# Transformer layers on one core: the loop over sequences laid out as straight code

## The chip, the cores and the metric

The kernel runs on one core of a Trainium2 chip. The metric is the device time of one execution in microseconds. A core has five engines that run their own instruction streams and meet at semaphores: TensorE (PE), VectorE (DVE), ScalarE (ACT), GpSimd (POOL) and SyncE (SP), which here only issues DMAs.

## The reference

The input is x of shape 8 x 512 x 128. Two residual parts follow each other:

```
x = x + mixer(layernorm(x))        # 16 heads of 8 channels, state size 64, gated, then a 128 x 128 product
x = x + two_layers(layernorm(x))   # the part that the change touches
```

`two_layers` runs this twice, with weights of its own each time:

```
h = shift_token(x)                       # half of the channels from the token before
q, k, v = split(h @ wqkv)                # 8 heads of 64
q, k = rotary_xpos(l2norm(q) * qs, l2norm(k) * ks)
o = local_attention(q, k, v)             # windows of 64, each with the window before, softmax
x = x + o @ wo
h = layernorm(shift_token(x)) * lg + lb
a, g = split(h @ w1 + b1)                # 341 each
x = x + (a * gelu(g)) @ w2 + b2
```

## The kernel before, in words

The program has two phases. `mixer_phase` (up to line 790) computes the mixer for the NB = 8 sequences one after the other; `over_sequences` writes the body for sequence 0 straight, the bodies 1 to 6 as a loop of one body (line 222, six iterations, five jumps back) and the body for 7 straight. `layers_phase` computes the two layers (DEPTH = 2). All activations stay in SBUF: `X1` holds tokens on the partitions, `XT` the transposed form.

In the layers the unit of work is `body(l, s, odd)`: layer l, sequence s, in four token tiles of 128 (t = 0 to 3). It is a software pipeline. Tile t of sequence s is projected to q, k and v (L1022, three products of split fp32 parts each), while the tile one back is transposed (L1140) and gets its scores (L1176, L1184), the tile two back has its probabilities transposed (L1148) and multiplied with v (L1163), and the tile three back has its output transposed (L1128). Feed-forward steps of the one or two sequences before are placed in the gaps by a fixed table of slots (L1035 to L1064, and L1022 again with `f_h2n_part`). So one body holds work of up to three sequences, and bodies follow each other without a barrier. The order on each engine is written by hand and equal in all bodies.

Every engine calls its own `body` through `over_layers` (line 949), so each has a loop of its own. In each layer the bodies s = 0 and 1 are written straight, then comes a loop of two bodies (s and s + 1, since the buffers of `hT_parts` alternate by `odd`), with s = 2 and s = 4 as its two iterations, and then s = 6 and 7 straight. `after(l, s)` places work on the weights behind the first two bodies of a layer. Behind the last layer two bodies run the pipeline empty.

Waits go by counts that grow over the whole program. The helper `has` (line 914) waits for `(l * NB + s + 1) * n + k`. Where s is a number of the program that is a constant; where s is the loop's register, register instructions compute it ahead of the wait, and `bass.ds(s * T, T)` takes its address from a register too. VectorE's L1406 comes once in every body, at t = 2: it makes the second part of the next sequence's shifted tokens.

Of the kernel before, what the change touches and what calls it, by code (L numbers as in the profile page):

```python
# [31 lines left out]
NB, T, D = 8, 512, 128  # L32
# [765 lines left out]
def layers_phase(nc, wf, consts, X1, XT, given, out):  # L798


    with ExitStack() as ctx:
# [147 lines left out]
        def over_layers(eng, body, after=lambda l, s: None):  # L949


            for l in range(DEPTH):
                for s in (0, 1):
                    body(l, s, s)
                    after(l, s)
                with eng.Fori(2, NB - 2, 2) as s:
                    body(l, s, 0)
                    body(l, s + 1, 1)
                body(l, NB - 2, 0)
                body(l, NB - 1, 1)  # L960
            for s in (NB, NB + 1):
                body(DEPTH - 1, s, s % 2)

# [5 lines left out]
        @block.sync  # L969
        def _(sp):  # L970
            sp.dma_start(tab[:, :, :, :].rearrange("p a t d -> p (a t d)"), consts[:, C_TAB:C_ONES]).then_inc(tab_loaded, 16)
            for l in range(1, DEPTH):
                sp.dma_start(w[l][:, :], wf[l]).then_inc(w_loaded, 16)
            credit(sp, "sp")

            def body(l, s, odd):

                for t in range(NT):
                    now = tile_back(l, s, t, 0)
                    if now:  # L980
                        G, u = now
                        has(sp, v_done, G, u + 1)
                        has(sp, pv_full, G, 2 * u - 6)
                        sp.dma_start(V_prev[WIN:P, u, :, :], V_here[0:WIN, u, :, :]).then_inc(shift_done[u][0], 16)
                        if u < NT - 1:
                            has(sp, pv_full, G, 2 * u - 4)
                            sp.dma_start(V_prev[0:WIN, u + 1, :, :], V_here[WIN:P, u, :, :]).then_inc(shift_done[u][0], 16)
                G = seq_back(l, s, 2)
                if G and G[0] == DEPTH - 1:
                    has(sp, out_done, G)  # L990
                    sp.dma_start(out[bass.ds(G[1], 1)].rearrange("a (t p) d -> p (a t) d", p=P),
                                 X1[:, bass.ds(G[1] * NT, NT), :]).then_inc(s_out, 16)

            over_layers(sp, body)

            sp.wait_ge(s_out, 16 * NB)

        @block.tensor
        def _(pe):
# [80 lines left out]
            def body(l, s, odd):  # L1080
                two, one = seq_back(l, s, 2), seq_back(l, s, 1)
                for t in range(NT):
# [83 lines left out]
                    if b1:  # L1166
# [12 lines left out]
                        for p in range(4):  # L1179
                            for e in range(2):  # L1180
                                r = slice(e * DH, (e + 1) * DH)
                                for win in range(2):
# [4 lines left out]
                                    if p == 3:  # L1187
                                        mm.then_inc(sim_full[0], 1)

            over_layers(pe, body, after)  # L1190

        @block.scalar
        def _(act):
# [62 lines left out]
            def body(l, s, odd):  # L1256
                for t in range(NT):
# [62 lines left out]
                    f_slot(l, s, t, "C", half)  # L1320

            over_layers(act, body, after)

        @block.gpsimd
# [335 lines left out]
```

## Time and profile before

| what | value |
|---|---|
| median of 3 runs | 1078.01 us |
| lowest, highest | 1074.71, 1079.4 us |
| the profiled execution's own time | 1074.18 us |
| its span in the profile | 1072.3 us |
| granted TensorE clock, mean | 0.96 of full speed |
| TensorE matmuls busy | 971.7 us (91%) |
| VectorE, ScalarE, GpSimd busy | 827.1, 700.4, 635.8 us |

The span is that of one execution under the profiler; its own time lies 1.88 us above it. Times of the rows are microseconds from the start of the span, unless marked ns. A clock of 1.00 is 2.4 GHz, 0.50 is 1.2 GHz. The mixer fills the span up to about 340 us, the layers the rest; layer 0 runs up to about 684 us.

### The profile page before, as it was taken

The page shows a single profiled execution, that of the slowest core. Times are in us where ns is not written, and L with a number is a line of the kernel's source. Part 1 is how long each engine was busy: PE and PEld are TensorE (multiplying, and loading weights), DVE is VectorE, ACT ScalarE, POOL GpSimd, SP SyncE. Part 2 cuts the span into 40 slices and gives each one's busy share as a digit, 9 for nine tenths or more (in the row PEclk, how much of TensorE's full clock was granted, in tenths as well). Part 3 has the DMA queues.
Part 4 walks back from the last instruction along what each step waited for, and adds up shares of the span by engine and source line. Part 5 has one row for each costly group of instructions (what it writes and reads, how often), then busy time and mean ns, then how long its engine had stood idle before and what let it go on. Part 6 is the DMA issues. An engine that isn't in the chain of part 4 may idle for free.

```text
span 1072.3 us, 30139 instructions
## 1 busy us (share of the span) xinstructions
PE 971.7 (91%) x10976; PEld 712.9 (66%) x10976; DVE 827.1 (77%) x1612; ACT 700.4 (65%) x1219; POOL 635.8 (59%) x504
## 2 busy tenths in 40 slices
PE   5989899899994779999899999999999899999985
PEld 2666666665663567677677777777777677777753
DVE  3577767877665688888688888888889788888852
ACT  5676677677561367776657867767767577677652
POOL 1432532542541688687676877777778668777620
PEclk9999989999997799999899999999999999999997
DMA  3300000000002110101101101101011011011100
GB/s 117 119 5 6 0 4 4 1 3 4 2 4 81 31 27 16 32 17 26 23 16 31 27 17 31 25 18 32 17 26 39 24 29 36 16 42 27 26 11 20
DMA packets 20988, 27.62 MB, mean 26 GB/s; under 512 B 3276, under 2 KB 13068, under 8 KB 20492
## 3 DMA queue, kind: packets, MB, share of 16 engines
q1 hardware_dynamic: 20876, 26.08, 9.7%
q8 instruction: 76, 1.25, 0.5%
q14 instruction: 36, 0.29, 0.1%
HBM read 8.28 MB, written 2.10 MB: 10 GB/s over the span
## 4 chain that ended last, share of the span: by engine, by line
PE 36%; POOL 12%; issue 10%; DVE 8%; ACT 3%; POOLq 0%; DVEq 0%; ACTq 0%
PE f_bank L1022 14%; POOL f_rnorm L1364 5%; PE f_bank L1163 5%; PE f_bank L1184 4%; PE f_bank L1064 4%; POOL f_rot L1368 3%; PE f_bank L1148 2%; POOL f_rot L1356 2%; PE f_bank L1140 2%; DVE f_hT_part L1406 2%; PE f_bank L1050 2%; DVE f_ssq L1494 2%; PE f_bank L1176 1%; POOL f_rstd L1342 1%; ACT f_sq L1264 1%
## 5 line engine op out<-in xcount | busy, mean ns | idle before, releaser
L1356 POOL TENSOR_TENSOR f_rot<-f_rot,f_by_sin 128x512 f32<-128x512 f32 x128 | 169.0, 1325 | 129.6 <-DVE f_by_sin L1487 129.4
L602 POOL TENSOR_SCALAR_AFFINE_SELECT m_AG<-m_AG 128x512 f32<-128x512 f32 x128 | 96.5, 776 | 176.4 <-DVE m_AG L764 176.4
L1364 POOL TENSOR_TENSOR f_rnorm<-f_ssq_c,f_half_neg 128x16 f32<-128x16 f32 x64 | 187.5, 2930 | 5.4
L1022 PE MATMUL f_bank<-f_wqkv_part,f_hT_part 128*128 128x512 f32 x576 | 172.7, 438 | 10.9 <-issue 10.9
L1022 PEld LDWEIGHTS f_bank<-f_wqkv_part,f_hT_part 128*128 128x128 f32 x576 | 107.4, 195 | 54.5 <-issue 35.7
L1368 POOL TENSOR_TENSOR f_rot<-f_rot,f_rnorm 128x1024 f32<-128x1024 f32 x64 | 121.8, 1903 | 9.2
L764 DVE TENSOR_TENSOR m_AG<-m_G,m_decay 128x512 f32<-128x512 f32 x128 | 82.4, 685 | 56.0 <-PE m_G L432 43.9
L1484 DVE TENSOR_TENSOR f_rot<-f_bank,f_cos_t 128x512 f32<-128x512 f32 x128 | 87.7, 685 | 32.4 <-ACT f_sq L1264 29.9
L1536 DVE TENSOR_REDUCE f_top<-f_bank 128x4 f32<-128x512 f32 x128 | 87.8, 686 | 25.3 <-PE f_bank L1184 25.2
L1264 ACT ACTIVATE f_sq<-f_bank 128x512 f32<-128x512 f32 x128 | 75.8, 592 | 39.2 <-PE f_bank L1022 35.0
L1277 ACT ACTIVATE f_V_here<-f_bank 128x512 f32<-128x512 f32 x64 | 38.3, 599 | 90.9 <-PE f_bank L1022 90.9
L1538 DVE TENSOR_TENSOR f_less<-f_bank,f_top 128x512 f32<-128x512 f32 x128 | 88.5, 692 | 4.4
L432 PE MATMUL m_G<-m_CT,m_BT 64*128 64x128 f32 x1024 | 80.0, 299 | 10.0 <-DVE m_AG L764 9.7
L1022 PE MATMUL f_bank<-f_h2n_part,f_w1s_part 128*128 128x512 f32 (+1 forms) x288 | 84.0, 420 | 3.4 <-DVE f_b1s L1417 1.8
L432 PEld LDWEIGHTS m_G<-m_CT,m_BT 64*128 64x128 f32 x1024 | 67.9, 200 | 27.3 <-issue 26.6
L1163 PEld LDWEIGHTS f_bank<-f_V_prev,f_PT 128*64 128x64 f32 x1024 | 65.0, 138 | 29.2 <-issue 26.8
L1271 ACT ACTIVATE f_probs<-f_less 128x512 f32<-128x512 f32 x128 | 80.3, 627 | 5.6 <-DVE f_less L1538 4.6
L1494 DVE TENSOR_REDUCE f_ssq<-f_sq 128x8 f32<-128x512 f32 x128 | 81.5, 679 | 0.5
L1140 PE MATMUL f_bank<-const,f_rot 128*128 128x128 f32 x512 | 69.2, 279 | 12.9 <-POOL f_rot L1368 12.7
L1297 ACT ACTIVATE f_PT<-f_bank 128x512 f32<-128x512 f32 x128 | 77.9, 610 | 3.0 <-PE f_bank L1148 2.4
L1148 PE MATMUL f_bank<-const,f_probs 128*128 128x128 f32 x512 | 71.2, 278 | 6.6 <-ACT f_probs L1271 6.6
L1163 PE MATMUL f_bank<-f_V_prev,f_PT 128*64 128x65 f32 x1024 | 74.4, 225 | 2.3 <-ACT f_PT L1297 1.9
(160 smaller groups left out, 2240.8 us busy)
## 6 DMA issues: line engine op xcount, KB each, us to landing
f_V_prev<-f_V_here SPq DMA_DIRECT2D x112, 130.0 KB, 2.2
f_w<-wf SPq DMA_DIRECT2D x2, 1557.0 KB, 7.0
X<-x SPq DMA_DIRECT2D x8, 256.0 KB, 2.9
out<-X SPq DMA_DIRECT2D x8, 256.0 KB, 3.3
m_w_whole<-wm SPq DMA_DIRECT2D x1, 1096.0 KB, 6.3
const<-consts SPq DMA_DIRECT2D x1, 816.0 KB, 5.0
m_of_i<-m_cum_parts SPq DMA_DIRECT2D x48, 8.0 KB
m_of_j<-m_cum_parts SPq DMA_DIRECT2D x48, 8.0 KB
```

The source lines that it names most:

```text
L432: mm = pe.matmul(psG[e][:, cols], BT[r, p, cols], CT[r, p, cols], start=True, stop=True)
L602: pool.affine_select(ag, ag, pattern=[[0, NT], [1, P]], compare_op=ALU.is_ge, fill=0.0, base=0, channel_multiplier=-1).then_inc(causal_don ...
L1022: mm = pe.matmul(out, stationary(a), moving(b), start=(i == 0), stop=(i == 2))
L1140: mm = pe.transpose(bank[:, p * P:(p + 1) * P], rot[:, u % 2, at:at + P], ident)
L1148: mm = pe.transpose(psS[e][:, p * P:(p + 1) * P], probs[:, e * 4 + p, :], ident)
L1163: mm = pe.matmul(psV[e][r, p * (DH + 1):(p + 1) * (DH + 1)], PT[:, e * 4 + p, r], V[:, u, 2 * p + e, :], start=True, stop=True)
L1356: pool.tensor_tensor(rot[:, u % 2, part], rot[:, u % 2, part], by_sin[:, part], ALU.add).then_inc(rot_done[0], 1)
L1364: pool.tensor_tensor(rnorm[:, :], ssq_c[:, :], half_neg[:, :], ALU.pow).then_inc(rnorm_done[0], 1)
L1368: pool.tensor_tensor(heads, heads, rnorm[:, :].unsqueeze(2).broadcast_to([P, 2 * HEADS, DH]), ALU.mult).then_inc(unit_done[0], 1)
L1494: dve.tensor_reduce(ssq[:, i * HEADS:(i + 1) * HEADS], sq[:, i, :].rearrange("p (h d) -> p h d", d=DH), AX.X, ALU.add).then_inc(ssq_done[0 ...
L1536: dve.tensor_reduce(top[:, h], scores, AX.X, ALU.max).then_inc(top_done[0], 1)
L1538: dve.tensor_tensor(less[:, h, :], scores, top[:, h].unsqueeze(2).broadcast_to([P, 4, P]), ALU.subtract).then_inc(less_done[0], 1)
```

## The change

The loop in `over_layers` goes. All eight bodies of a layer are written one after the other on every engine. s is a number in all of them, so the waits compare with constants and addresses are fixed; `odd` is s % 2, as it was. `after(l, s)` is now called for every s, and does something only for s = 0 and 1, as before. The mixer's loop stays.

```diff
             for l in range(DEPTH):
-                for s in (0, 1):
-                    body(l, s, s)
+                for s in range(NB):
+                    body(l, s, s % 2)
                     after(l, s)
-                with eng.Fori(2, NB - 2, 2) as s:
-                    body(l, s, 0)
-                    body(l, s + 1, 1)
-                body(l, NB - 2, 0)
-                body(l, NB - 1, 1)
             for s in (NB, NB + 1):
                 body(DEPTH - 1, s, s % 2)
```

## Rows read from the trace of the kernel before

**Rows 1.** The page, part 1: busy time of each engine, share, instructions.

```profile
PE 971.7 (91%) x10976; PEld 712.9 (66%) x10976; DVE 827.1 (77%) x1612; ACT 700.4 (65%) x1219; POOL 635.8 (59%) x504
```

**Rows 2.** The page, part 2: the span in 40 slices of 26.8 us, in tenths.

```profile
PE   5989899899994779999899999999999899999985
...
PEclk9999989999997799999899999999999999999997
```

**Rows 3.** Chain that ended last, layers: start us, length us, what.

```profile
497.32 1.67 DVE f_hT_part L1406
...
512.62 4.19 issue
...
545.10 1.67 DVE f_hT_part L1406
...
586.46 1.67 DVE f_hT_part L1406
...
669.01 1.67 DVE f_hT_part L1406
...
751.68 1.67 DVE f_hT_part L1406
...
835.04 1.67 DVE f_hT_part L1406
...
850.80 3.84 issue
...
924.18 1.67 DVE f_hT_part L1406
```

**Rows 4.** Instructions of L956: durations ns min/median/max, first and last start us.

```profile
L956 PEldq COMPARE_BRANCH  x4: 83/2085/4438, 511.9 to 939.3; - x4
...
L956 DVEq COMPARE_BRANCH  x4: 50/59/74, 514.9 to 942.2; - x4
...
L956 PEldq COMPARE_BRANCH  x1: 4087/4087/4087, 850.1 to 850.1; - x1
```

**Rows 5.** Instructions of L222, the mixer's loop, TensorE's queue.

```profile
L222 PEldq COMPARE_BRANCH  x6: 76/208/240, 91.4 to 287.8; - x6
```

**Rows 6.** DMA by queue (packets, MB, share): 100 to 290, 601.4 to 684.05, 512 to 530.

```profile
q1 hardware_dynamic: 848, 0.44, 1.0%
...
q8 instruction: 8, 0.13, 0.7%
...
q8 instruction: 3, 0.05, 1.5%
```

**Rows 7.** Chain at the first jump, in body 5, at the second jump.

```profile
516.80 4.20 PE f_bank L1022 x9
...
527.90 2.27 PE f_bank L1022 x9
...
560.40 2.28 PE f_bank L1022 x9
...
569.25 2.28 PE f_bank L1022 x9
...
854.64 3.06 PE f_bank L1022 x9
...
865.12 2.29 PE f_bank L1022 x9
```

**Rows 8.** Windows: us, busy PE, PEld, DVE, ACT, POOL (x), PEclk, DMA share, GB/s.

```profile
516.80:521.00 4.20, 4.20 (x10) 3.23 (x11) 0.41 (x1) 1.71 (x3) 0.00 (x0) 0.50 0.16 34
...
601.40:642.70 41.30, 40.67 (x446) 30.84 (x442) 36.28 (x76) 29.71 (x52) 31.81 (x22) 1.00 0.11 25
```

**Rows 9.** Waits of matmuls, 601.4 to 684.05: total us, times, longest; the longest row.

```profile
PE f_bank L1148 <- ACT f_probs L1271: 0.7, 2, 0.3
```

**Rows 10.** Instructions of L914, TensorE's queue, whole span: durations ns.

```profile
L914 PEldq ALU_OP  x194: 32/32/36, 425.9 to 934.7; - x194
...
L914 PEldq FUSED_REGOPS  x52: 37/37/42, 425.8 to 923.5; - x52
```

## The prediction

> **What bounds the kernel now.** The page's first part names TensorE: its matmuls are busy 971.7 of 1072.3 us, 91%; the next engine has 77% [rows 1]. The slices say where [rows 2]: nearly every slice of the layers reads 9 for PE, that is 90% or more, and so does the line of its clock. So in the layers nothing is to be gained on VectorE, ScalarE or GpSimd unless TensorE waits for it. The question for this change is what one body costs, and what a body costs that ends with a jump back.
>
> The chain of work that ended last answers it. One instruction that comes once in each body is L1406, and the distances of its starts are the length of a body [rows 3]. In layer 0: 545.10 to 586.46 is 41.36 us, and 669.01 to 751.68 is two bodies in 82.67, 41.33 each. Against that, 497.32 to 545.10 is 47.78. In layer 1: 751.68 to 835.04 is two bodies in 83.36, 41.68 each, and 835.04 to 924.18 is two in 89.14. So one body in each layer is some 6 us too long, and in both the chain has a piece "issue", 4.19 us at 512.62 and 3.84 us at 850.80: TensorE stood idle for nothing that a semaphore shows.
>
> The rows of line 956 say what it was [rows 4]. The loop has two iterations in each layer (s = 2 and s = 4), so each engine runs its compare-and-branch twice a layer: once taken, once not. On TensorE's queue the one at 511.9 took 4438 ns and the one at 850.1 took 4087 ns. The two that are not taken, the last of them at 939.3, took 83 ns each (the least is 83, and a median of 2085 lies between 83 and 4087). Of the other engines VectorE has the longest, 74 ns. So the price of the loop sits on one engine, and it is the engine that bounds the kernel.
>
> Is it the jump or something else of that place? The mixer's loop has five jumps back on TensorE, and there the median is 208 ns and the longest 240 [rows 5]. The DMA view tells the two loops apart. Between 100 and 290 us, while the mixer loops, no instruction packet moves at all; the queues show hardware_dynamic alone [rows 6]. In the layers instruction packets move all the time: 8 of q8 in the two bodies between 601.4 and 684.05, and 3 of q8 between 512 and 530, beside the stall [rows 6]. I read that as: the mixer's body stays where the engine can reach it, the two-body loop of the layers does not, and a jump back in it must wait for code.
>
> **The change, part by part.** It removes the jump at the end of s = 3 in each layer, the test at the end of s = 5, and the register arithmetic that s as a register needs. It lays s = 2 to 5 out straight. No operation, wait, tile or order changes.
>
> Removed, the two taken jumps. For each I compare the chain from the end of the L1184 group to the start of the second L1022 group, with and without the jump [rows 3, 7]. That start in body 5 is 560.40, where no idle time stands ahead of it. With it: 512.62 to 527.90, 15.28 us. Without it (body 5): 560.40 to 569.25, 8.85 us. The difference is 6.43 us. It splits into 4.19 us of idle time, 4.20 - 2.28 = 1.92 us for the same nine L1022 matmuls, and 0.32 us in the groups behind them. The last two are the clock: it reads 1.00 in bodies that have no jump, and 0.50 in the stretch 516.8 to 521.0 right after the engine had stood still [rows 8]. The second jump: 850.80 to 865.12 is 14.32 us, 5.47 more than 8.85: 3.84 idle, 3.06 - 2.28 = 0.78 for the nine matmuls, 0.85 in the groups behind [rows 3, 7]. Together 6.43 + 5.47 = 11.9 us. By the body lengths of [rows 3] it is (47.78 - 41.33) + (89.14 - 83.36) = 6.45 + 5.78 = 12.2 us. I take 12.0. All of it is on the path, since TensorE is busy 40.7 of 41.3 us in a body without a jump, VectorE 36.3 and GpSimd 31.8 [rows 8]: time that they are given at the jump they have no use for.
>
> Does a new wait take its place? What would be late next is seen in a body without a jump: there no wait of matmuls for another engine in two whole bodies adds up to more than 0.7 us [rows 9]. Those waits are inside the 41.33 already.
>
> The jumps of the other four engines: at most 0.074 us each [rows 4], ahead of a time in which these engines wait for TensorE. Worth nothing in the sum.
>
> Removed, the register work. In the bodies of the loop TensorE's queue runs 194 + 52 register instructions of 32 and 37 ns at L914, the wait helper [rows 10]: 31 in each of eight bodies, 1.0 us a body. If they lay on the path, 194 x 32 + 52 x 37 ns = 8.1 us more would be gained. They don't: a body inside the loop takes 41.36 us, a straight one 41.33 [rows 3]. At the most 0.03 x 8 = 0.2 us. The work that hides them is the array itself, which is 98% busy there. I take 0. The cover would only be gone where the array waits for the queue.
>
> Added, straight code in place of a second pass. Code is fetched in either form: 3 packets of q8 between 512 and 530, inside the loop, and 8 in two straight bodies [rows 6]. What the other engines fetch more is of that kind too. No row shows what a straight run of four more bodies costs, so I bound it: from the nearest rows, below by nothing (straight bodies are as long as looped ones), above by one wait of the size of the jump's, 6.4 us, in each layer (more than one is rival 4). I take nothing, because from s = 6 of layer 0 to s = 1 of layer 1 four bodies in a row are straight already, and L1406 goes through them at 41.33 us a body [rows 3].
>
> Of the Trainium skill one rule speaks against the gain. The row first: the taken jumps at L956 took 4438 and 4087 ns [rows 4]. Advanced Engine Details and Errata, Control Flow Timing, gives about 108 ns for a compare-and-branch; by it the loops would cost 0.4 us in four executions on TensorE and the time would stay. The trace agrees with it only where a branch isn't taken (83 ns). Runtime: NRT & Kernel Launch, Instruction fetch mechanics, says that a taken branch whose target isn't among the loaded blocks must wait for a fetch; with that rule the trace agrees, and it parts the mixer's jumps from these.
>
> **Sum.** The profiled execution took 1074.18 us, 1.88 us more than its span. 1074.18 - 12.0 = 1062.2 for one like it. It was 3.8 us below the median of the runs shown, 1078.01, and just below the lowest of them, 1074.71. On the scale of the median: 1078.0 - 12.0 = 1066.0 us, 1.1% faster.
>
> **Rivals.**
> 1. The idle time goes, the clock's dips stay (they would come where TensorE next rests). Gain 4.19 + 3.84 = 8.0, time 1070.0. For it: the clock also drops elsewhere in the kernel, to 7 in the 13th and 14th slice [rows 2]. Against: those drops lie at the change of phase, and in the layers the clock reads 1.00 in every body without a jump. Chance 5%.
> 2. The register work was on the path after all where the queue runs short. Gain 12.0 + 8.1, time 1057.9; half of it 1062. For it: 246 instructions; against: 41.36 next to 41.33. Chance 4%.
> 3. The stall belongs to the place in the code, not to the jump: a fetch is late there, straight or not. Then nothing is gained, 1078.0. For it: nothing but that the profile calls it "issue". Against: the two branches that fall through at the same line took 83 ns, and the stall begins with the branch. The skill's rule of about 108 ns a branch ends here too, as a cheap jump leaves the idle time without a cause in the loop. Chance 4%.
> 4. Slower: straight code makes fetches late on TensorE in the middle of bodies, since it now walks through 16 different bodies. One late fetch costs what the jump cost, 4 us idle and 2 of clock. With one in each of the eight bodies that were looped it is 8 x 6.1 - 12.0 = 37 us more, 1115. It decides from three such waits on (3 x 6.1 = 18 against 12 + 5.4 for slower by 0.5%: 1083.4). Against: in 83 us of straight bodies 8 packets were fetched [rows 6] and the largest wait of matmuls was 0.7 us in all, for ScalarE [rows 9]. Chance 3%.
> 5. Forecast: both stalls with their clock go and nothing comes. Chance 84%.
>
> **How the numbers follow.** A median moves here by what the three runs show, 1074.7 to 1079.4, so about 0.5% (5.4 us) is what can be told from no change. The forecast's own range is 1066.0 with 11.0 to 13.0 for the gain and -3.5 and +2.5 for the median: 1061.5 to 1069.5. Taking in rival 1 and half of rival 2 it is 1061.0 to 1070.5; outside lie rivals 3 and 4 and part of the scatter, below 2 in 10. Faster by over 0.5% (below 1072.6): forecast, rivals 1 and 2, 0.93. Within 0.5%: rival 3, and little of rival 4, 0.05. Slower: rival 4, 0.02.
>
> **What would show it.** In the changed kernel's profile no row of line 956 is a branch; the two "issue" pieces of about 4 us before L1022 are gone from the chain; the distances of L1406 are about 41.4 us in layer 0 from s = 3 on and about 41.7 in layer 1; the clock reads 1.00 throughout both layers; the span is near 1060.3. The forecast is wrong if an "issue" of microseconds stands anywhere else in the layers, if a body is longer than 41.4 (41.8 in layer 1), or if TensorE's first L1022 of s = 4 now waits for VectorE or GpSimd.

## The result and the profile after

| | before | after |
|---|---|---|
| median, lowest to highest | 1076.36 (1073.57 to 1079.4, 4 runs) | 1062.32 (1060.71 to 1063.63, 4 runs) |
| span of the profiled execution | 1072.3 | 1059.0 |
| its own time | 1074.18 | 1060.71 |
| granted clock, mean | 0.96 | 0.967 |

The change makes the kernel faster: ratio 0.9868, 95% interval 0.9834 to 0.9902, so 14.0 us by the medians. The forecast was 1066.0 us with a range of 1061.0 to 1070.5.

The page of the changed kernel answers to [rows 1] and [rows 2]: busy time and instructions, then two lines of the 40 slices (of 26.5 us now).

```profile
PE 964.0 (91%) x10976; PEld 706.6 (67%) x10976; DVE 826.9 (78%) x1612; ACT 699.5 (66%) x1219; POOL 635.8 (60%) x504
...
PE   5989989989994679999999999999999999999986
...
PEclk9999999999997699999999999999999999999997
```

The matmuls are as many as before and are busy 7.7 us less: their number did not change, but fewer ran at the low clock. In the layers PE now reads 9 in each slice from the 16th to the 38th, where two slices of before had an 8.

The chain that ended last, one row a body, answers to [rows 3] (L1406 is L1401 here).

```profile
453.43 1.67 DVE f_hT_part L1401
...
494.76 1.67 DVE f_hT_part L1401
...
536.10 1.67 DVE f_hT_part L1401
...
577.41 1.67 DVE f_hT_part L1401
...
784.11 1.67 DVE f_hT_part L1401
...
825.89 1.67 DVE f_hT_part L1401
...
867.71 1.67 DVE f_hT_part L1401
...
909.48 1.67 DVE f_hT_part L1401
...
951.22 1.67 DVE f_hT_part L1401
```

The distances are 41.33, 41.34 and 41.31 us in layer 0 and 41.78, 41.82, 41.77 and 41.74 in layer 1. The bodies of 47.8 us and of 47.5 us are gone, and so are the two pieces "issue" of 4.19 and 3.84 us. At the place of the first jump the chain and the windows of the changed kernel read as follows (chain: start, length; windows: stretch, us, busy PE, PEld, DVE, ACT, POOL, clock).

```profile
509.30 0.87 PE f_bank L1179 x32
510.18 2.28 PE f_bank L1017 x9
...
519.02 1.61 PE f_bank L1017 x6
```

```profile
509.70:518.50 8.80, 8.80 (x114) 7.23 (x110) 7.91 (x18) 7.16 (x13) 7.22 (x6) 1.00 0.15 32
```

From the end of the L1179 group to the second group of projections it is 8.84 us, with the clock at 1.00, where [rows 3, 7] had 15.28 us. The clock reads 1.00 from 440 to 1000 us, and 0.88 in the stretch 343 to 440, at the start of layer 0, where it had fallen in the kernel before as well.

**Where the 13.3 us of the two spans are.** The same stretch can be cut out of every kernel of this study: from this VectorE operation in the third body of layer 0 to the last one of layer 1. Before it is 455.93 to 965.86, 509.93 us (the first of these is a row of the same chain as [rows 3]); after it is 453.43 to 951.22, 497.79 us. That is 12.14 us, what the prediction had worked out as 11.9 to 12.2. The rest, 1.2 us, lies outside of the layers' steady part. It is a balance: the stretch begins 2.5 us earlier, and what follows it takes 1.3 us longer (107.8 against 106.4). Of the 2.5 us, 2.4 are there before the layers begin, where TensorE's first wait starts at 342.9 us before and at 340.5 after; the mixer's code is the same in both. The mean clock between 100 and 300 us, in the mixer, was 0.95 in the profiled execution of before and 0.97 in that of after; behind the stretch it was 0.95 and 0.93. So of the 14.0 us between the medians some 12 are the change. The rest is most likely how long the clock was low elsewhere in these few executions. The eleven traces of this study that leave the mixer alone show it: from VectorE's first gate operation in the mixer to its eighth it is 269.9 to 270.8 us in the six, after among them, whose clock was low for 20.4 us between 20 and 305 us, 272.5 and 272.6 in the two with 27.2 us, and 273.1 to 273.5 in the three, before among them, with 30.6. For the executions without a trace it is not shown.

### The profile page after: what moved, and what is told of

It is laid out like the page before. It is cut to its first block, busy times and chain, and to the rows that moved or that the text cites. A ratio compares the mean times of both kernels' runs of the same rounds, so it can differ in the third digit from the quotient of the medians.

```text
span 1059.0 us, 29409 instructions
## 1 busy us (share of the span) xinstructions
PE 964.0 (91%) x10976; PEld 706.6 (67%) x10976; DVE 826.9 (78%) x1612; ACT 699.5 (66%) x1219; POOL 635.8 (60%) x504
## 4 chain that ended last, share of the span: by engine, by line
PE 32%; POOL 14%; issue 10%; DVE 8%; ACT 3%; POOLq 0%; DVEq 0%; ACTq 0%
PE f_bank L1017 13%; POOL f_rnorm L1359 6%; PE f_bank L1158 4%; PE f_bank L1059 4%; PE f_bank L1179 4%; POOL f_rot L1363 4%; POOL f_rot L1351 3%; DVE f_hT_part L1401 2%; PE f_bank L1143 2%; DVE f_ssq L1489 2%; PE f_bank L1045 2%; PE f_bank L1135 2%; PE f_bank L1171 1%; POOL f_rstd L1337 1%; ACT f_sq L1259 1%
## 5 line engine op out<-in xcount | busy, mean ns | idle before, releaser
L1017 PE MATMUL f_bank<-f_wqkv_part,f_hT_part 128*128 128x512 f32 x576 | 170.0, 433 | 2.9 <-issue 2.9
L432 PEld LDWEIGHTS m_G<-m_CT,m_BT 64*128 64x128 f32 x1024 | 66.5, 197 | 27.9 <-issue 27.2
L1135 PE MATMUL f_bank<-const,f_rot 128*128 128x128 f32 x512 | 69.4, 280 | 13.3 <-POOL f_rot L1363 13.2
```

The lines of the kernel that those rows point to most:

```text
L432: mm = pe.matmul(psG[e][:, cols], BT[r, p, cols], CT[r, p, cols], start=True, stop=True)
L1017: mm = pe.matmul(out, stationary(a), moving(b), start=(i == 0), stop=(i == 2))
L1135: mm = pe.transpose(bank[:, p * P:(p + 1) * P], rot[:, u % 2, at:at + P], ident)
```

## The experiments

For each kernel three numbers are given: its median with the ratio to the runs of before on the same chip, the stretch of the layers as defined above, out of its one trace, and what the trace shows at the jumps. The stretch is the sharper measure, since the mixer's clock doesn't enter it. It rests on one trace each.

| kernel | median, us | ratio, 95% interval | stretch, us | against after's 497.79 |
|---|---|---|---|---|
| before | 1076.36 | | 509.93 | +12.14 |
| after | 1062.32 | 0.9868 (0.9834 to 0.9902) | 497.79 | |
| TensorE alone straight | 1069.58 | 0.9936 (0.9917 to 0.9955) | 503.98 | +6.19 |
| TensorE alone with loops | 1075.75 | 1.0004 (0.9984 to 1.0024) | 511.18 | +13.39 |
| loops of one pass | 1064.03 | 0.9875 (0.9852 to 0.9898) | 497.78 | -0.01 |
| layer 0 alone straight | 1066.24 | 0.9907 (0.9884 to 0.993) | 503.45 | +5.66 |
| short jumps | 1064.42 | 0.9891 (0.9862 to 0.992) | 498.20 | +0.41 |
| TensorE and VectorE straight | 1063.54 | 0.9889 (0.9865 to 0.9912) | 498.24 | +0.45 |
| VectorE alone with loops | 1068.04 | 0.9935 (0.991 to 0.9959) | 502.92 | +5.13 |
| mixer in pairs | 1074.82 | 0.9997 (0.9973 to 1.0021) | 497.82 | +0.03 |
| mixer straight | 1057.88 | 0.9829 (0.9803 to 0.9856) | 497.86 | +0.07 |
| mixer in loops of one pass | 1060.33 | 0.9882 (0.9857 to 0.9907) | 497.89 | +0.10 |

**1. TensorE alone straight.**

```diff
+                if eng is nc.tensor:
+                    for s in range(NB):
+                        body(l, s, s % 2)
+                        after(l, s)
+                else:
+                    ...
```

> TensorE alone runs the layers' bodies laid out straight; the four other engines keep their loops with the jump back. Theory (the cost is TensorE's jump back): the whole gain comes, 1076 - 12 to 13 = about 1063 to 1064 us, the same as with every engine straight within 2 us, and no piece 'issue' of 4 us ahead of the first L1022 group of s = 4. Rival (the register work and jumps of the other engines carry part of it): slower than all-straight by that part, 1066 or more.

Measured: 1069.58 us. Only about half of the gain came, so my theory missed and the rival, that the other engines' loops carry part of it, came out. The stretch of the layers tells which half: body for body layer 0 is as in the kernel after, 41.3 us, and in layer 1 829.27 to 919.18 is two bodies in 89.91 us, 6.3 too many. The waits of 840 to 860 us in that kernel (who waited for whom, us, times, longest):

```profile
POOL f_rot L1361 <- DVE f_by_sin L1492: 7.0, 1, 7.0
PEld f_bank L1027 <- DVE f_by_sin L1492: 5.3, 2, 4.5
DVE f_rot L1489 <- issue: 5.2, 1, 5.2
PE f_bank L1027 <- DVE f_by_sin L1492: 4.3, 1, 4.3
```

TensorE waited 4.3 us for VectorE, and VectorE for nothing that the profile shows. The rows of VectorE's jump there, and its first operation behind it:

```profile
L961 DVEq COMPARE_BRANCH  x1: 63/63/63, 847.3 to 847.3; - x1
L961 DVEq MOVE  x1: 36/36/36, 850.5 to 850.5; - x1
```

```profile
847.19 0.69 DVE L1543 TENSOR_TENSOR f_less<-f_bank,f_top 128x512 f32<-128x512 f32 x1
853.05 0.69 DVE L1489 TENSOR_TENSOR f_rot<-f_bank,f_cos_t 128x512 f32<-128x512 f32 x1 [5.17 <-issue]
```

The branch took 63 ns, but the instruction behind it started 3.2 us later and the first operation 5.7 us later. Between 844 and 856 us the second of the two instruction queues, q14, moved 4 packets; between 513 and 525, around the jump of layer 0, it moved none. There the instruction behind VectorE's branch started 0.3 us later and the first operation 0.6 us later. In the kernel before, q14 moved nothing during TensorE's long branch of 511.9 to 516.4 us, and q8 one packet; I read q14 as a queue of other engines' code, which no run shows for VectorE by itself. In the kernel before, the same thing stands, under TensorE's own stall (its rows of L956, 852 to 860 us, and its queues from 850.5 to 862):

```profile
L956 DVEq COMPARE_BRANCH  x1: 63/63/63, 853.1 to 853.1; - x1
L956 PEldq FUSED_REGOPS  x1: 41/41/41, 854.2 to 854.2; - x1
L956 DVEq MOVE  x1: 36/36/36, 856.1 to 856.1; - x1
```

```profile
q8 instruction: 2, 0.03, 1.1%
q14 instruction: 4, 0.03, 0.8%
```

So VectorE's jump in layer 1 was as late as TensorE's, and one stall covered the other. Taking away TensorE's alone gives its full gain in layer 0 and uncovers VectorE's in layer 1.

**2. TensorE alone with loops.** The mirror image (`if eng is not nc.tensor` takes the straight bodies).

> The mirror image: TensorE keeps the loop, the four others are straight. Theory: nothing is gained, 1076 us within 3, the two pieces 'issue' of 4.2 and 3.8 us stay and with them two drops of the clock. Rival: a visible gain of 3 us or more.

Measured: 1075.75 us, ratio 1.0004. Nothing is gained, as expected; its stretch is even 1.25 us longer than before's. The branches of TensorE in it:

```profile
L961 PEldq COMPARE_BRANCH  x4: 83/2090/4457, 510.7 to 939.2; - x4
```

The other four engines' loops cost nothing that shows while TensorE has its own.

**3. Loops of one pass.** Every engine keeps s in a register, but nothing jumps back.

```diff
-                with eng.Fori(2, NB - 2, 2) as s:
-                    body(l, s, 0)
-                    body(l, s + 1, 1)
+                for first in (2, 4):
+                    with eng.Fori(first, first + 2, 2) as s:
+                        body(l, s, 0)
+                        body(l, s + 1, 1)
```

> Every engine computes its waits and addresses for s = 2 to 5 from a register, as in the loop before, but each pair of bodies is a loop of one pass, so that nothing jumps back. Theory: time as with all bodies straight, about 1063 us, bodies of 41.35 us in layer 0. Rival (the register work is on the path): up to 8.1 us more, 1066 to 1071, and bodies of 42.0 to 42.3 us.

Measured: 1064.03 us; the stretch is 497.78 us, equal to after's within 0.01. Its trace has as many register instructions on TensorE as [rows 10]. Each loop of one pass still ends with a compare-and-branch; none of the four is taken, and each took 74 ns:

```profile
L914 PEldq ALU_OP  x194: 32/32/36, 427.2 to 924.0; - x194
...
L914 PEldq FUSED_REGOPS  x52: 37/37/37, 427.1 to 912.7; - x52
...
L957 PEldq COMPARE_BRANCH  x4: 74/74/74, 513.3 to 928.5; - x4
```

So all of the gain in the layers is the taken jumps, and the 246 register instructions cost nothing. The rival that gave them up to 8.1 us is out.

**4. Layer 0 alone straight.** `if l == 0` takes the straight bodies, on every engine.

> Layer 0 straight, layer 1 with its loop, on every engine. Theory: the jump of layer 0 is gone and with it 6.4 us, the one of layer 1 stays and costs 5.5 to 5.8: about 1070 us. Rival (something outside of the jumps changed): a value away from the middle between 1076 and 1063 by more than 3 us.

Measured: 1066.24 us where about 1070 was expected, 3.8 us off by the medians. By the condition written down for the rival, more than 3 us from the middle between 1076 and 1063, the rival came out, by 0.3 us. The stretch speaks against it: it is 6.48 us shorter than before's and 5.66 longer than after's, which is the expected split of 6.4 and 5.8. What the medians have beyond it lies outside the stretch. It is of the size of the scatter there, and its cause is not shown.

**5. Short jumps.** All bodies straight, and a loop of two passes with one do-nothing instruction ahead of body s = 4.

```diff
                 for s in range(NB):
+                    if s == 4:
+                        with eng.Fori(0, 2, 1) as turn:
+                            eng.nop(nofuse=True)
                     body(l, s, s % 2)
```

> The bodies are straight, and on every engine, in each layer, a loop of two passes with one do-nothing instruction in it stands ahead of body s = 4: a taken jump back of a few instructions at the place where the long one was. Theory (the jump costs because its target's code has to be fetched): the branch takes about 0.2 us on TensorE as in the mixer, no clock drop, time within 1 us of all-straight, about 1063. Rival (a taken branch itself, or leaving the straight order, costs 4 us on TensorE): 1074 to 1076.

Measured: 1064.42 us, 2.1 us above after by the medians where at most 1 was expected; the stretch is 0.41 us longer than after's. The do-nothing instruction left no row in the trace, so a pass holds the loop's own counting and its branch alone. TensorE's four branches (two taken, two not):

```profile
L955 PEldq COMPARE_BRANCH  x4: 76/146/225, 513.8 to 846.1; - x4
```

A taken branch back of a few instructions takes TensorE 0.22 us at the place where the long one took 4.4. The clock reads 1.00 there. So the price isn't that of a taken branch as such.

**6. The mixer in pairs.** The layers straight; the mixer's loop made too long in the same way.

```diff
-            with eng.Fori(1, NB - 1) as s:
-                body(s, True, True)
+            with eng.Fori(0, NB // 2 - 1) as pair:
+                body(pair * 2 + 1, True, True)
+                body(pair * 2 + 2, True, True)
```

> The layers straight; the mixer's loop takes two bodies a pass, three passes, two jumps back instead of five. Theory (a loop body too long to be kept makes the jump dear): instruction packets move all through the mixer and each of the two jumps takes about 4 us on TensorE, so 6 to 12 us slower than all-straight layers: 1068 to 1075. Rival (it is only the layers' jump that is dear): 1062 to 1063.

Measured: 1074.82 us, as slow as the kernel before (ratio 0.9997), with two jumps in place of five. Branches on TensorE, then the instruction queues between 100 and 290 us, where [rows 6] had none:

```profile
L222 PEldq COMPARE_BRANCH  x3: 83/3603/3777, 134.3 to 301.9; - x3
```

```profile
q8 instruction: 21, 0.34, 0.8%
q14 instruction: 1, 0.01, 0.0%
```

The two taken jumps took 3.78 and 3.60 us, where with one body in the loop the median was 0.208 [rows 5]. What the layers lost by their jumps, the mixer now loses: this is the cause produced on purpose in another phase. The bodies say where. From one of VectorE's gate operations to the next it is 46.35 and 45.42 us in the two intervals that hold the jumps, and 37.9 to 40.4 in the other five. That code is fetched all through is not by itself what costs: with the mixer laid out straight (experiment 8) as many packets move in the same 190 us and no such interval is longer than 40.1 us.

```profile
q8 instruction: 19, 0.31, 0.7%
q14 instruction: 7, 0.06, 0.1%
```

The difference to after by the medians, 12.5 us for two jumps, is somewhat above the 6 to 12 expected.

**7. TensorE and VectorE straight, and VectorE alone with loops.** Two kernels made for what the first experiment had shown, with `if eng is nc.tensor or eng is nc.vector` and `if eng is not nc.vector`.

> TensorE and VectorE straight in the layers; ScalarE, GpSimd and SyncE keep their loops. Theory formed from the run with TensorE alone straight (VectorE's jump in layer 1 waits for code too, about 5.5 us, and lay hidden under TensorE's): the whole gain comes, 1062 to 1065 us, and no body in layer 1 is longer than 41.9 us. Rival (any other engine's jump, or the engines being in different forms, costs what is missing): 1067 or more.

> VectorE alone keeps its loop. Theory: layer 0 runs through at 41.3 us a body, as there VectorE's jump has its code at hand; in layer 1 one body is 6 to 6.5 us too long; time 1067 to 1070 us. Rival (VectorE's jumps cost nothing): 1062 to 1064.

Measured: 1063.54 us and 1068.04 us. With both straight the stretch is 0.45 us longer than after's, so ScalarE, GpSimd and SyncE keep their loops for next to nothing. With VectorE's loops alone it is 5.13 us longer. These rows of its chain (one a body, around the place) say where: 827.88 to 875.27 is 47.39 us, the bodies beside it 41.68 and 41.69, and the body of layer 0 at the same place, 538.28 to 579.56, 41.28. That is 5.7 us too long, where 6 to 6.5 was expected.

```profile
538.28 1.67 DVE f_hT_part L1411
...
579.56 1.67 DVE f_hT_part L1411
...
786.20 1.67 DVE f_hT_part L1411
...
827.88 1.67 DVE f_hT_part L1411
...
875.27 1.67 DVE f_hT_part L1411
...
916.96 1.67 DVE f_hT_part L1411
```

**8. The mixer straight too.** `over_sequences` with all eight bodies in a row; this is the fastest kernel of the study.

```diff
-            body(0, False, True)
-            with eng.Fori(1, NB - 1) as s:
-                body(s, True, True)
-            body(NB - 1, True, False)
+            for s in range(NB):
+                body(s, s > 0, s < NB - 1)
```

> The layers straight and the mixer's eight bodies straight too. Theory: the mixer's five jumps cost TensorE 0.2 us each, partly ahead of a full queue, so 0 to 1 us is gained on all-straight layers: 1061 to 1063. Rival (any jump back is dear): 4 us or more gained. Other rival (straight code in the mixer is fetched late): slower than 1064.

Measured: 1057.88 us, ratio 0.9829 (0.9803 to 0.9856); 4.4 us below after, where 0 to 1 was expected; by the medians that is the rival's size, 4 us or more. The two intervals overlap (0.9834 to 0.9902 for after), so that it beats before is shown, and by how much it beats after is not. All its six executions lie below after's four (1058.4 the highest, 1060.71 the lowest). To see whether the jumps or the register work carry it, the bodies were also made loops of one pass each.

> Layers straight; in the mixer each of the bodies 1 to 6 is a loop of one pass: s comes from a register, nothing jumps back. Laying the mixer out straight gained 4.4 us where 0 to 1 was expected. Theory A (the jumps cost it): as with the mixer straight, about 1058 us. Theory B (the register work costs it): as with the mixer's loop, about 1062 us.

Measured: 1060.33 us, ratio 0.9882 (0.9857 to 0.9907), between the two. It doesn't decide: its trace has 30 ALU_OP rows in all, where after has 678, so the waits of these loops had become constants and this kernel had no register work in the mixer either. What can be read is one body where the clock does not fall. These are starts of VectorE's gate operation in consecutive sequences, in the kernel after and in this one:

```profile
221.60 0.75 DVE L754 TENSOR_SCALAR m_gate<-m_Y,m_w_rest 128x512 f32<-128x512 f32 x1
...
259.46 0.75 DVE L754 TENSOR_SCALAR m_gate<-m_Y,m_w_rest 128x512 f32<-128x512 f32 x1
```

```profile
256.97 0.75 DVE L755 TENSOR_SCALAR m_gate<-m_Y,m_w_rest 128x512 f32<-128x512 f32 x1
...
294.67 0.75 DVE L755 TENSOR_SCALAR m_gate<-m_Y,m_w_rest 128x512 f32<-128x512 f32 x1
```

37.86 us with the loop, 37.70 without: 0.16 us for a jump with its register work, about 1 us over the mixer, as expected. The rest of the 4.4 us is open. The traces point at the mixer: from its first gate operation to its eighth it is 268.1 us with the mixer straight and 266.2 in loops of one pass, both below all eleven traces with the loop (269.9 to 273.5). The clock explains the second, low for 6.8 us between 20 and 305 us, but not the first, low for 20.4 us as in after: at that low clock the loop takes 1.9 to 2.7 us more, above the 1 us expected. Where the rest of that sits is not shown.

**9. Two that did not test what they were for.** One was to move VectorE's code by 64 do-nothing instructions, to see whether its late jump moves with the blocks in which code is fetched; the other was to hold TensorE up for 4 us without a jump.

```diff
+            for _ in range(64):
+                dve.nop(nofuse=True)
             dve.wait_ge(loaded, loads)
```

```diff
                 for s in range(NB):
+                    if s == 4 and eng is nc.tensor:
+                        for _ in range(45):
+                            eng.nop(nofuse=True)
                     body(l, s, s % 2)
```

> As with TensorE alone straight, but VectorE's code of the layers is moved by 64 do-nothing instructions ahead of it. Theory (what is still at hand at VectorE's jump depends on where the loop lies against the blocks in which code is fetched): the late jump moves, that is, it appears in layer 0 as well, or goes from layer 1; the profile shows it as the time from VectorE's branch to its next instruction (0.3 us in layer 0 and 3.2 us in layer 1 without the shift). Rival (layer 1's jump is late for what is done in layer 1): again 0.3 and 3.2 us.

> All straight, but TensorE runs 45 do-nothing instructions ahead of body s = 4 in each layer, where the loop's jump was. No operation of the reference is changed. Theory (the clock falls because the array stood still, whatever kept it): an idle piece of 3 to 5 us in each layer, the clock at half in the microseconds behind it, and 1 to 2 us more lost in each than the idle time itself. Rival (the fall belongs to the jump or its fetch): the idle time alone is lost and the clock stays at 1.00.

Measured, one execution each: 1067.62 us with a stretch of 503.66 us, and 1067.12 us with 497.61 us. Neither trace has room for such instructions. VectorE's setup shows no added time. TensorE's queue goes from its last wait of s = 3 to its first of s = 4 in 2.14 us, as in after, and both traces have 29409 instructions. The do-nothing instructions were not in the program that ran. So the first is a repeat of TensorE alone straight (503.98 us) and the second one of after (497.79 us), and they serve as that: a stretch repeats within 0.3 us, while the whole time of the second, single run is 3.5 us above the highest of after's four. Of the 6.4 us by which its span is above that of after, 5.1 lie ahead of the stretch. So with it, five executions of the program of after reach from 1060.71 to 1067.12 us.

What the second was to show, another row shows. In the kernel with TensorE alone straight the array stood still for VectorE and not for a jump of its own, and its clock reads, in the stretch of the wait and the one behind it:

```profile
850.10:854.40 4.30, 0.04 (x1) 0.00 (x0) 1.35 (x4) 3.25 (x5) 0.00 (x0) 1.00 0.01 4
854.40:858.10 3.70, 3.50 (x22) 1.99 (x24) 2.45 (x6) 1.37 (x2) 3.47 (x4) 0.59 0.00 0
```

1.00 while it waited, 0.59 when it had work again. With VectorE's loops alone it is the same: 0.99 in 848.5 to 852.6 us, 0.57 in 852.6 to 856.5. So in the layers the drop of the clock goes with the standing still, whoever causes it.

## Why the prediction was right, and where not

**The place and the mechanism: right.** The forecast said that in each layer one taken jump back on TensorE cost some 4 us of idle time and some 2 us of low clock, and that both would go. The chain after has neither. Its first jump's place reads 8.84 us where 8.85 was taken as the price without a jump. Four kernels bound the cause: TensorE's loops alone give back all of it (experiment 2), register work without a jump none of it (3), a short jump 0.2 us (5), a long jump in the mixer 3.6 to 3.8 us (6). That a jump is dear only where code must be fetched for it was argued from instruction packets ahead of the result. Experiments 5 and 6 came out as it says: the same place and a near target is cheap, another place and a far target is dear. The wait for the packet itself no row shows. Of the two rules of the Trainium skill weighed there, the one of Advanced Engine Details and Errata, Control Flow Timing, is within a factor of two or so for the short jumps (0.22 us, with 0.11 stated) and fails for the long ones by a factor of 40; the one of Runtime: NRT & Kernel Launch, Instruction fetch mechanics, is what experiments 5 and 6 came out by.

**The sum: right for the layers, 2 us short for the medians.** Forecast 12.0, measured in the layers 12.14, by the medians 14.0. The 2 us between them are not explained by a term of the change; most likely the few executions met the clock differently outside the layers. The base was off too: the forecast started from 1078.01, and the later medians of before are 1073.9 to 1076.4. So its 1066.0 was 3.7 us above the 1062.32 measured, inside the range by the width that the range gave to the scatter.

One reading behind the sum was off without harm. The 83.36 us of 751.68 to 835.04 were taken for two bodies of 41.68; after has 41.34 and 41.78 there, so the bodies of layer 1 are 41.8 us long from s = 3 on. The dear pair, 89.14 in before, is 83.59 in after: 5.55 us, not 5.78.

**The clock as part of the price: right.** Rival 1 (only the idle time goes, 8.0 us, 1070) is out: the clock reads 1.00 at the place, and the stretch of the layers is 12.14 us shorter, not 8.0.

**The register work: right.** 0.0 us of the possible 8.1 (experiment 3), so rival 2 is out.

**No new wait, and no late fetches in straight code: right.** Bodies of 41.3 to 41.4 and of 41.8 us all through both layers; rivals 3 and 4 are out. Two of the signs were drawn too tightly: one body of layer 1 is 41.82 us, 0.02 above the line named, and the clock is not 1.00 at the start of layer 0.

**The step that failed:** "The jumps of the other four engines: at most 0.074 us each ... Worth nothing in the sum." The same holds for "the price of the loop sits on one engine". It read the branch's own duration. On TensorE's queue the wait is in that duration; on VectorE's it is not, it stands between the branch and the next instruction: 3.2 us to the next instruction and 5.7 us to the next operation in layer 1. The cost of that jump is 5.1 to 6.2 us (experiments 7 and 1), and it came to nothing only because TensorE's stall of the same moment lay over it. As the change took both away at once the sum stayed right; on this point that was luck. Had the change been made on TensorE alone, the same working would have forecast the full 12.0 us, and 6.1 came, by the medians of that experiment (1075.68 to 1069.58). The prediction named the cover ("ahead of a time in which these engines wait for TensorE") but not what the jump costs when that cover is gone.

**Open.** Why VectorE's jump is late in layer 1 and not in layer 0, though both loops hold the same operations per pass but for the steps that end a layer; the test for it did not run as meant. One difference no run tests: in layer 1 the store of a finished sequence (`out<-X`, 256 KB) moves around the time of the jump. Traffic alone would not do it, as in layer 0 no q14 packet was needed at all. And what more than 1 us a straight mixer gains.

## What to carry to other kernels

Ask of a loop how long its body is for each engine, not how many jumps it has: in this kernel a jump of a short body cost about 0.2 us and two of a long one 12 us, and two short bodies joined into one long loop body lost what laying out another loop had won. Look for the price of a jump in the time from the branch to the engine's next operation, on every engine, and take all engines' jumps away at once, since one engine's stall hides another's. Where a stretch of steady bodies can be cut out of the trace, compare that: it repeated within 0.3 us here, while whole times of one kernel scatter by 2 to 10 us.

## What the runs showed of the hardware that was not expected

- A dear jump shows in two ways. TensorE's wait is inside the branch's row (4438, 4087 ns). VectorE's is not: its branch reads 63 ns, and the instruction behind it starts 3.2 us later.
- VectorE paid for the jump twice: 3.2 us to the first instruction behind it and 2.5 us more to its first operation, with four q14 packets in the 12 us around it. In layer 0 the same two steps took 0.3 us each.
- A loop's register work was free on TensorE's queue: with its 246 instructions the stretch differed by 0.01 us.
- The clock read 1.00 while the array stood still for VectorE and 0.59 in the 3.7 us after it; behind TensorE's own stall it read 0.50 for 4.2 us.
